# Row targets of the expert blocks in one VectorE operation, GpSimd's block loop written out, and the values of two batch rows in one product of the second attention

## The chip, the cores and the metric

The kernel runs on one core of a Trainium2 chip. The metric is the time of one execution on the device, in microseconds (us); lower is better. The core's engines work side by side and wait for one another through semaphores: TensorE (PE) multiplies matrices, VectorE (DVE) and ScalarE (ACT) work element by element, GpSimd (POOL) does some element work here and issues the indirect transfers, and SyncE (SP) issues most other transfers.

## The reference, cut to what matters

Two layers run over 128 batch rows of 64 tokens with 128 numbers each (8192 tokens), all in float32. Each layer is a cross attention with a gate and then a mixture of 8 experts of which every token uses 2. The parts that the change touches are the second attention (16 heads of 8) and the expert part of both layers:

```python
qh = (q @ wq + bq).reshape(b, -1, H, HD).transpose(0, 2, 1, 3)
kh = (k @ wk + bk).reshape(b, -1, H, HD).transpose(0, 2, 1, 3)
vh = (v @ wv + bv).reshape(b, -1, H, HD).transpose(0, 2, 1, 3)
scores = jax.nn.softmax(jnp.einsum('bhqd,bhkd->bhqk', qh, kh), axis=-1)
attn = jnp.einsum('bhqk,bhkd->bhqd', scores, vh)
...
h1 = jnp.einsum('th,eih->tei', x, w1)
h3 = jnp.einsum('th,eih->tei', x, w3)
y = jnp.einsum('tei,ehi->teh', jax.nn.silu(h1) * h3, w2)
out = jnp.einsum('te,teh->th', expert_w, y)
```

The first layer's experts have one hidden layer of 512 with gelu and biases; the second layer's (above) have 256 with gated silu.

## The kernel before, in words

The program runs in stages, one after the other: set-up and the first attention, with the router's work for the first experts beside it; the tables of the first experts; the blocks of the first experts (tag `m0`); a combine; the second attention (tag `a1`), again with routing beside it; the blocks of the second experts (tag `m1`); a combine.

**Expert blocks** (`expert_blocks`, called once a layer, `gated` for the second). Routing has scattered every token twice into `rows_dram`, sorted by expert, as a payload of 130 numbers: the 128 inputs, the row of `pairs_dram` to which the expert's answer belongs (column D), and the weight of the expert. The blocks are 71 (NB) pieces of 256 rows, each of one expert. For a block b:

- SP loads its rows (L1463, ring of 8 buffers) and its expert's weights (L1467).
- ACT splits the weights (L1528, `up_hi`) and the turned rows (L1548, `xT_hi`) into a rounded part, and DVE makes the rest (L1571 `up_lo`, L1581 `xT_lo`), so that PE can multiply in three passes (L1476 to L1478).
- In the gated stage ACT makes silu (L1534), DVE multiplies (L1578, `hidden`), PE multiplies back (L1512, `p_back`) and ACT writes the weighted answer, in two halves, to one of four `result` buffers (L1559). It first waits until the scatter that last read that buffer has landed.
- DVE makes `padding` (L1587): 0 for the rows of the block that are real, a very large number for those beyond its expert's last row.
- POOL adds `padding` and the row numbers that came with the rows into `targets` (L1612), and then issues two indirect transfers (L1615), one for each half of `result`, which scatter 128 rows each to `pairs_dram`. Rows with a target out of bounds are dropped.

Every engine walks the blocks with `over_blocks`: the first 16 and the last ones are written out, and 48 in the middle run in a hardware loop of 6 turns of 8 blocks. POOL's own order matters for what follows. In one turn it adds the targets of block c and then scatters block c-1:

```python
            if exists(c - 1):
                pool.wait_ge(targets_ready, c)
                pool.wait_ge(result_ready, 2 * c)
            if exists(c):
                pool.wait_ge(padding_ready, c + 1)
```

**Tables** (`make_tables`). A chain of small DVE operations turns the counts of the experts into `limits` and `starts` for the 71 blocks.

**Second attention** (`attention_1`). It works on 16 groups g of 512 tokens (8 batch rows), with 8 units u, one for each batch row. While the units of group g run, the inputs of group g+1 are prepared. In unit u PE makes the scores of a unit (L1839), turns the exponentials of an earlier one (L1848), multiplies with the values of a still earlier one (L1860), folds the heads (L1919), and then does one piece for the next group: turn rows (u=0), turn context rows (u=1), queries (u=2, L1882), keys (u=3, L1885), and values (u=4 and u=6, L1896). For the values ACT had copied the turned context into `ctxT` with every batch row twice (L1965, 128x1024), so that a product of one batch row fills 128 rows of the result, both halves alike; four products at u=4, four at u=6. After each four, ACT copies the pieces into `values` (L1997, four copies of 64x128). DVE takes the maximum and subtracts it (L2056, L2061), divides (L2069, L2076) and does the routing's small steps; POOL spreads the keys over heads (L2035) and scatters the routed rows (L413). Routing runs in rounds of two groups; from group 3 on an odd group turns and normalises the routed rows (L541, ACT L567, ACT L354 `r_xT`) and an even one has the router's products (L331) and the choice of experts on DVE. The routing's last steps and scatters run after the last group, and the blocks of the second experts start behind them.

Of the kernel before, what the change touches and what calls it, by code (L numbers as in the profile page):

```python
# [42 lines left out]
NOWHERE = 1 << 20  # L43
# [59 lines left out]
class StreamedRouting:  # L103
# [8 lines left out]
    def __init__(self, nc, sb, sem, p_turn, router, router_b, sum_eps, gates, gate_col, consts, rows_dram, tables,  # L112
# [13 lines left out]
        self.ids, self.stride = sb("r_ids", [P, T, 2], I32), sb("r_stride", [P, T, 2], I32)  # L126
        self.zero_ids = sb("r_zero_ids", [P, T, 2], I32)
# [144 lines left out]
    def make_tables(self, vec):  # L272
# [40 lines left out]
        step(v.tensor_tensor(self.tables["limits"][:], count_b, offset_b, ALU.subtract))  # L313
# [48 lines left out]
    def begin_on_pool(self, pool):  # L362
        T = self.TILES
        self.nc.gpsimd.memset(self.three_halves[:], 1.5).then_inc(self.const_done, 1)
        self.nc.gpsimd.iota(self.ids[:], pattern=[[P, T], [TOK, 2]], base=0, channel_multiplier=1).then_inc(self.const_done, 1)
        self.nc.gpsimd.iota(self.stride[:], pattern=[[0, T], [0, 2]], base=T * P, channel_multiplier=0).then_inc(self.const_done, 1)
        self.nc.gpsimd.iota(self.zero_ids[:], pattern=[[0, T], [0, 2]], base=0, channel_multiplier=0).then_inc(self.const_done, 1)
        self.nc.gpsimd.memset(self.one[:], 1.0).then_inc(self.const_done, 1)
        pool.wait_ge(self.const_done, 5)
# [17 lines left out]
    def number(self, pool, h):  # L387
# [5 lines left out]
        g.tensor_tensor(self.payload(h)[:].bitcast(I32)[:, :, :, D], self.ids[:], self.zero_ids[:], ALU.add).then_inc(self.numbered, 1)  # L393
# [24 lines left out]
class SecondRouting(StreamedRouting):  # L418
# [8 lines left out]
    def __init__(self, nc, sb, sem, p_turn, router, gates, gate_col, consts, rows_dram, tables, x_sb, stats, ident, ring):  # L427
# [9 lines left out]
        self.ids, self.stride = sb("r_ids", [P, T, 2], I32), sb("r_stride", [P, T, 2], I32)  # L437
        self.zero_ids = sb("r_zero_ids", [P, T, 2], I32)
# [138 lines left out]
    def begin_on_pool(self, pool):  # L577
        T, g = self.TILES, self.nc.gpsimd
        g.iota(self.ids[:], pattern=[[P, T], [TOK, 2]], base=0, channel_multiplier=1).then_inc(self.const_done, 1)
        g.iota(self.stride[:], pattern=[[0, T], [0, 2]], base=T * P, channel_multiplier=0).then_inc(self.const_done, 1)  # L580
        g.iota(self.zero_ids[:], pattern=[[0, T], [0, 2]], base=0, channel_multiplier=0).then_inc(self.const_done, 1)
        pool.wait_ge(self.const_done, 3)
# [756 lines left out]
def routing_constants(nc, sb, new_sem):  # L1339
# [12 lines left out]
    def on_pool(pool):  # L1352
        done = 0
        for name, (pattern, per_row) in counted.items():
# [3 lines left out]
            if name == "region":  # L1358
# [3 lines left out]
                continue  # L1362
            if name == "order":
# [20 lines left out]
def expert_blocks(nc, stack, new_sem, tag, gated, weights_dram, rows_dram, out_dram, tables, slot_id, ident, scratch_landed, bias_dram):  # L1384
# [43 lines left out]
    padding = [sb(f"padding{i}", [P, 2], I32) for i in range(4)]  # L1428
    padding_ready, targets_ready, result_ready = sem("padding_ready"), sem("targets_ready"), sem("result_ready")
# [135 lines left out]
    def _(vec):  # L1565
        def steps(b, i, q):
# [35 lines left out]
    def _(pool):  # L1602
        def steps(b, i, q):
            c = b - 1
            n, m, l = (i - 1) % RING, (i - 1) % 4, (i - 2) % 4
            if exists(c - 1):
                pool.wait_ge(targets_ready, c)
                pool.wait_ge(result_ready, 2 * c)
            if exists(c):
                pool.wait_ge(padding_ready, c + 1)  # L1610
                pool.wait_ge(rows_in[n], 16 * uses(i, q, -1))
                nc.gpsimd.tensor_tensor(targets[m][:], padding[m][:], rows[n][:].bitcast(I32)[:, :, D], ALU.add).then_inc(targets_ready, 1)  # L1612
            if exists(c - 1):
# [6 lines left out]
        over_blocks(pool, steps)  # L1620
# [73 lines left out]
def attention_1(nc, stack, new_sem, wq1, bq1, wk1, bk1, wv1, bv1, wo1, bo1, x_sb, ctx_sb, ident, gates, stats, mean, rstd, tmp,  # L1694
# [29 lines left out]
    xT, ctxT = sb("xT", [P, MT]), sb("ctxT", [P, GU, 2, S])  # L1724
# [18 lines left out]
    p_values = ps("p_values", [P, 4, 4 * 4 * DH1])  # L1743
# [84 lines left out]
    def _(pe):  # L1828
        def steps(g, j):
            nxt = exists(g + 1, NM)  # L1830
            for u in range(GU):
# [51 lines left out]
                if u == 3 and nxt:  # L1883
                    pe.wait_ge(queries_ready, 2 * (g + 2))
                    nc.tensor.matmul(p_turn[:], w_key[:], ctxT[:, :, 0, :], start=True, stop=True).then_inc(keys_made, 1)  # L1885
# [48 lines left out]
    def _(act):  # L1934
        def steps(g, j):
            nxt = exists(g + 1, NM)
            for u in range(GU):
# [23 lines left out]
                if u == 1 and nxt:  # L1961
                    act.wait_ge(ctx_turned, g + 2)
                    if exists(g, NM):
                        act.wait_ge(values_made, 2 * (g + 1))
                    nc.scalar.copy(ctxT[:], p_turn[:].rearrange("p (b s) -> p b s", s=S).unsqueeze(2)  # L1965
                                   .broadcast_to([P, GU, 2, S])).then_inc(ctxT_ready, 1)
# [18 lines left out]
                if u in (4, 6) and nxt:  # L1985

                    n = 2 * (g + 1) + (u - 4) // 2
                    act.wait_ge(values_made, n + 1)
                    if exists(g - 1, NM):
                        act.wait_ge(heads_made, GU * g)  # L1990
                    for jj in range(2):
# [147 lines left out]
```

## Time and profile before

| | |
|---|---|
| time, median of 3 runs | 2228.12 us (2225.82 to 2230.33) |
| the profiled execution: its time | 2230.52 us |
| its span in the profile | 2228.8 us |
| mean granted clock of PE over the span | 0.919 |
| PE busy | 1876.1 us (84%) |
| DVE busy | 1444.4 us (65%) |
| ACT busy | 1521.0 us (68%) |
| POOL busy | 1169.5 us (52%) |

The span is what the profile sees of the execution; the 1.7 us that the time has more lie around it. Positions in the program are given as microseconds from the start of the span. The busy shares are means over stages with different limits, so each stage is read by itself. The blocks of the first experts lie at about 1105 to 1366, the second attention at 1410 to 1962, the blocks of the second experts at 1968 to 2185.

### The profile page before, as it was taken

How to read it: one execution, taken by the hardware profiler on the slowest of the kernel's cores; microseconds unless marked ns; L12 is line 12 of the kernel's file. 1: busy time of each engine (PE TensorE's matmuls, PEld its weight loads, DVE VectorE, ACT ScalarE, POOL GpSimd, SP SyncE). 2: the span in 40 equal slices, each digit the busy share in tenths (PEclk: the TensorE clock that was granted, in tenths of full speed). 3: DMA queues.
4: the chain of work that ended last, by engine and by line, in shares of the span. 5: the costliest groups of instructions: out<-in, count | busy, mean ns of one | idle time of the engine just before them, and what ended most of it. 6: DMA issues, size and time to landing. Idle time of an engine off the chain costs nothing. (4 is left out here: it accounts for less than half of the span.)

```text
span 2228.8 us, 48333 instructions
## 1 busy us (share of the span) xinstructions
PE 1876.1 (84%) x14249; PEld 1721.3 (77%) x14249; DVE 1444.4 (65%) x3573; ACT 1521.0 (68%) x4582; POOL 1169.5 (52%) x1398
## 2 busy tenths in 40 slices
PE   2699999999999999996199993299999999459980
PEld 2599999999999999995199993167777777359980
DVE  3677778787887877875344444357777777546661
ACT  1488888888887888884088883267777665346760
POOL 2233334545463635455457776233466666648884
PEclk9699999999999999998599997599999999579995
DMA  9999910000000000000277775500000000157867
GB/s 205 167 165 164 160 22 10 12 8 16 5 17 2 21 3 17 5 16 16 71 245 229 226 227 146 158 1 1 7 20 21 19 19 22 41 175 233 241 186 228
DMA packets 197920, 197.72 MB, mean 89 GB/s; under 512 B 17886, under 2 KB 168821, under 8 KB 197568
## 3 DMA queue, kind: packets, MB, share of 16 engines
q1 hardware_dynamic: 163264, 152.72, 28.9%
q0 software_dynamic: 17664, 33.88, 4.6%
q10 hardware_dynamic: 16768, 8.39, 1.7%
q8 instruction: 108, 1.77, 0.3%
q14 instruction: 116, 0.95, 0.2%
HBM read 119.68 MB, written 81.28 MB: 90 GB/s over the span
## 5 line engine op out<-in xcount | busy, mean ns | idle before, releaser
L1215 POOL TENSOR_TENSOR a_probs<-a_exps,a_rsums 128x512 f32<-128x512 f32 x256 | 266.1, 1039 | 403.6 <-DVE a_rsums L1113 395.4
L1086 ACT ACTIVATE a_exps<-a_p_scores,a_negmax 128x128 f32<-128x128 f32 x1024 | 364.8, 378 | 1.5 <-DVE a_negmax L1117 1.5
L413 POOL DMA_INDIRECT rows_dram<-a_r_payload,a_r_slots x256 | 256.2, 1001 | 82.7 <-issue 55.7
L971 PE MATMUL a_p_scores<-a_kvT,a_queries 128*128 128x128 f32 x2048 | 272.0, 276 | 0.0
L971 PEld LDWEIGHTS a_p_scores<-a_kvT,a_queries 128*128 128x128 f32 x2048 | 252.9, 193 | 0.0
L2035 POOL TENSOR_TENSOR a_key_heads<-a_keys,a_head_mask 128x512 f32<-128x512 f32 x128 | 132.8, 1038 | 198.8 <-PE a_p_scores L1839 186.2
L1122 DVE TENSOR_TENSOR a_probsT_lo<-a_p_probsT,a_probsT_hi 128x512 fp32r<-128x512 f32 x256 | 177.1, 692 | 76.2 <-ACT a_probsT_hi L1071 74.7
L1086 ACT ACTIVATION_READ_ACCUMULATOR a_exps<-a_p_scores,a_negmax 128x1 f32 x1024 | 220.9, 216 | 0.0
L1117 DVE TENSOR_REDUCE a_negmax<-a_p_scores 128x4 f32<-128x512 f32 x256 | 174.7, 682 | 56.1 <-PE a_p_scores L971 50.3
L1071 ACT CAST a_probsT_hi<-a_p_probsT 128x512 fp32r<-128x512 f32 x256 | 151.4, 591 | 80.8 <-PE a_p_probsT L980 80.1
L1615 POOL DMA_INDIRECT pairs_dram<-m0x_result,m0x_targets x142 | 160.3, 1129 | 55.8 <-issue 53.6
L1129 DVE TENSOR_TENSOR a_attended_lo<-a_p_attended,a_attended_hi 128x512 fp32r<-128x512 f32 x256 | 177.0, 692 | 4.5 <-ACT a_attended_hi L1078 2.2
L1054 ACT COPY a_queries<-a_p_queries 128x512 f32<-128x512 f32 x256 | 157.5, 615 | 23.4 <-PE a_p_queries L930 23.4
L1078 ACT CAST a_attended_hi<-a_p_attended 128x512 fp32r<-128x512 f32 x256 | 151.0, 590 | 31.9 <-PE a_p_attended L930 6.9
L1615 POOL DMA_INDIRECT pairs_dram<-m1x_result,m1x_targets x142 | 147.1, 1036 | 33.5 <-issue 22.8
L928 PE MATMUL a_p_queries<-a_latT_hi,score_hi 128*128 128x256 f32 x512 | 149.6, 292 | 8.7 <-issue 5.6
L2056 DVE TENSOR_REDUCE a_negmax<-a_p_scores 128x8 f32<-128x512 f32 x128 | 88.5, 692 | 103.3 <-PE a_p_scores L1839 101.5
L980 PE MATMUL a_p_probsT<-ident,a_probs 128*128 128x128 f32 x1024 | 154.2, 273 | 0.0
L928 PE MATMUL a_p_proj<-a_attended_hi,value_hi 128*128 128x256 f32 x512 | 151.5, 296 | 0.7 <-DVE a_attended_lo L1129 0.7
L930 PE MATMUL a_p_queries<-a_latT_hi,score_lo 128*128 128x256 f32 x512 | 145.4, 284 | 0.0
L929 PE MATMUL a_p_queries<-a_latT_lo,score_hi 128*128 128x256 f32 x512 | 145.3, 284 | 0.0
L929 PE MATMUL a_p_proj<-a_attended_lo,value_hi 128*128 128x256 f32 x512 | 143.1, 280 | 0.0
(324 smaller groups left out, 5743.4 us busy)
## 6 DMA issues: line engine op xcount, KB each, us to landing
m0x_weights<-m_weights_dram SPq DMA_DIRECT2D x71, 514.0 KB
rows_dram<-a_blank SPq DMA_DIRECT2D x64, 520.0 KB, 11.6
m1x_weights<-m_weights_dram SPq DMA_DIRECT2D x71, 384.0 KB
m0x_rows<-rows_dram SPq DMA_DIRECT2D x71, 130.0 KB
m1x_rows<-rows_dram SPq DMA_DIRECT2D x71, 130.0 KB
m0c_pairs<-pairs_dram SPq DMA_DIRECT2D x32, 256.0 KB, 4.9
m1c_pairs<-pairs_dram SPq DMA_DIRECT2D x32, 256.0 KB, 6.0
ctx_sb<-in_ctx_dram ACTq DMA_DIRECT2D x8, 512.0 KB
```

Of the source, the lines that this page charges most:

```text
L413: pool.indirect_dma_start(out=self.rows_dram, out_offset=bass.IndirectOffsetOnAxis(ap=self.slots(h)[:, t, k:k + 1], axis=0), in_=self.payl ...
L928: nc.tensor.matmul(o, w_hi, m_hi, start=start, stop=False)
L929: nc.tensor.matmul(o, w_hi, m_lo, start=False, stop=False)
L971: last = nc.tensor.matmul(p_scores[u % 2][:, i, :], queries[:, 4 * half + i, b, :, :], kvT[j][:, b, :, :], start=True, stop=True)
L980: last = nc.tensor.transpose(p_probsT[u % 2][:, i * P:(i + 1) * P], probs[u % 2][:, i, :], ident[:])
L1054: nc.scalar.copy(queries[:, c, :, :, :].rearrange("p b h s -> p h b s"), p_queries[:]).then_inc(queries_ready, 1)
L1086: last = nc.scalar.activation(exps[u % 2][:, i, :], p_scores[u % 2][:, i, :], ACT.Exp, bias=negmax[u % 2][:, i:i + 1], accum_out=sums[u % ...
L1117: nc.vector.tensor_reduce(negmax[u % 2][:], p_scores[u % 2][:], AX.X, ALU.max, negate=True).then_inc(max_ready, 1)
L1122: nc.vector.tensor_tensor(probsT_lo[u % 2][:], p_probsT[u % 2][:], probsT_hi[u % 2][:].bitcast(F32), ALU.subtract).then_inc(probsT_lo_read ...
L1129: nc.vector.tensor_tensor(attended_lo[:, own, b, :], p_attended[:], attended_hi[:, own, b, :].bitcast(F32), ALU.subtract).then_inc(attende ...
L1215: nc.gpsimd.tensor_tensor(probs[us % 2][:], exps[us % 2][:], rsums[us % 2][:].unsqueeze(2).broadcast_to([P, 4, P]), ALU.mult).then_inc(pro ...
L1615: pool.indirect_dma_start(out=out_dram, out_offset=bass.IndirectOffsetOnAxis(ap=targets[l][:, h:h + 1], axis=0), in_=result[l][:, h, :], i ...
```

## The change

It has three parts. First, DVE makes `targets` itself, in one operation: the greater of (slot minus limit) and the row number, where slots and limits are scaled such that the difference is below zero for real rows and beyond the bounds for the others. Row numbers therefore travel as float32, and the tables have one operation more. POOL's addition goes, and so do the `padding` buffers. Second, POOL's blocks are all written out in the program instead of looped, and POOL waits only for the targets and results of the block that it scatters. Third, `ctxT` holds each batch row once, and one product takes two neighbouring batch rows (128 columns): four products at u=4 serve all 8 batch rows. ACT's copies stay at u=4 (even batch rows) and u=6 (odd ones).

```diff
@@ make_tables
-        step(v.tensor_tensor(self.tables["limits"][:], count_b, offset_b, ALU.subtract))
+        step(v.tensor_tensor(count_b, count_b, offset_b, ALU.subtract))
+        step(v.tensor_scalar(self.tables["limits"][:], count_b, -0.5, float(NOWHERE), ALU.add, ALU.mult))
@@ expert_blocks, VectorE
-                nc.vector.tensor_scalar(padding[m][:], slot_id[:], tables["limits"][:, bass.ds(b - 1, 1)], float(NOWHERE),
-                                        ALU.is_ge, ALU.mult).then_inc(padding_ready, 1)
+                vec.wait_ge(rows_in[(i - 1) % RING], 16 * uses(i, q, -1))
+                nc.vector.scalar_tensor_tensor(targets[m][:], slot_id[:], tables["limits"][:, bass.ds(b - 1, 1)], rows[(i - 1) % RING][:, :, D],
+                                               ALU.subtract, ALU.max).then_inc(targets_ready, 1)
@@ expert_blocks, GpSimd
-            c = b - 1
-            n, m, l = (i - 1) % RING, (i - 1) % 4, (i - 2) % 4
-            if exists(c - 1):
-                pool.wait_ge(targets_ready, c)
-                pool.wait_ge(result_ready, 2 * c)
+            c, l = b - 2, (i - 2) % 4
             if exists(c):
-                pool.wait_ge(padding_ready, c + 1)
-                pool.wait_ge(rows_in[n], 16 * uses(i, q, -1))
-                nc.gpsimd.tensor_tensor(targets[m][:], padding[m][:], rows[n][:].bitcast(I32)[:, :, D], ALU.add).then_inc(targets_ready, 1)
-            if exists(c - 1):
+                pool.wait_ge(targets_ready, c + 1)
+                pool.wait_ge(result_ready, 2 * (c + 1))
                 for h in range(2):
...
-        over_blocks(pool, steps)
+        for b in range(NB + 2):
+            steps(b, b % RING, b // RING)
@@ attention_1, TensorE
-                    if uv % 4 == 0:
-                        pe.wait_ge(values_ready, 4 * gv + uv // 2 + 2)
+                    if uv == 0:
+                        pe.wait_ge(values_ready, 2 * (gv + 1))
...
-                if u in (4, 6) and nxt:
-                    if u == 6 or exists(g, NM):
-                        pe.wait_ge(values_ready, 4 * (g + 1) + u - 4)
-                    for b in range(4):
-                        last = nc.tensor.matmul(p_values[:, b, :], ctxT[:, 2 * (u - 4) + b, :, :], w_value[:],
-                                                start=True, stop=True)
+                if u == 4 and nxt:
+                    if exists(g, NM):
+                        pe.wait_ge(values_ready, 2 * (g + 1))
+                    for k in range(GU // 2):
+                        last = nc.tensor.matmul(p_values[:, k, :], ctxT[:, 2 * k:2 * k + 2, :], w_value[:], start=True, stop=True)
@@ attention_1, ScalarE
-                    nc.scalar.copy(ctxT[:], p_turn[:].rearrange("p (b s) -> p b s", s=S).unsqueeze(2)
-                                   .broadcast_to([P, GU, 2, S])).then_inc(ctxT_ready, 1)
+                    nc.scalar.copy(ctxT[:], p_turn[:].rearrange("p (b s) -> p b s", s=S)).then_inc(ctxT_ready, 1)
...
-                            src = p_values[rows, :, cut].rearrange("p b (i jj d) -> p b i jj d", i=4, jj=2)[:, :, :, jj, :]
+                            src = p_values[odd * S:odd * S + S, :, half * S:half * S + S].rearrange("p k (i jj d) -> p k i jj d", i=4, jj=2)
```

How the program's order moves on POOL, at the start of the second experts' blocks; `targets` and `result` have four buffers each (0 to 3). Before:

```order
L1612 TENSOR_TENSOR m1x_targets0<-m1x_padding0,m1x_rows0 128x2
L1612 TENSOR_TENSOR m1x_targets1<-m1x_padding1,m1x_rows1 128x2
L1615 DMA pairs_dram<-m1x_result0,m1x_targets0 16384x128 x2
L1612 TENSOR_TENSOR m1x_targets2<-m1x_padding2,m1x_rows2 128x2
L1615 DMA pairs_dram<-m1x_result1,m1x_targets1 16384x128 x2
L1612 TENSOR_TENSOR m1x_targets3<-m1x_padding3,m1x_rows3 128x2
L1615 DMA pairs_dram<-m1x_result2,m1x_targets2 16384x128 x2
```

And in the changed kernel:

```order
L1618 DMA pairs_dram<-m1x_result0,m1x_targets0 16384x128 x2
L1618 DMA pairs_dram<-m1x_result1,m1x_targets1 16384x128 x2
L1618 DMA pairs_dram<-m1x_result2,m1x_targets2 16384x128 x2
L1618 DMA pairs_dram<-m1x_result3,m1x_targets3 16384x128 x2
L1618 DMA pairs_dram<-m1x_result0,m1x_targets0 16384x128 x2
```

POOL now has nothing but scatters, and those of a block stand behind no work for the next block. On DVE the operation on the targets keeps its place between `xT_lo` and `up_lo` and changes its form. Before:

```order
L1578 TENSOR_TENSOR m1x_hidden1<-m1x_silu1,m1x_p_up11 128x512
L1581 TENSOR_TENSOR m1x_xT_lo1<-m1x_p_x,m1x_xT_hi1 128x256
L1587 TENSOR_SCALAR m1x_padding0<-r_slot_id,limits 128x2
L1571 TENSOR_TENSOR m1x_up_lo1<-m1x_weights3,m1x_up_hi1 128x512
L1578 TENSOR_TENSOR m1x_hidden0<-m1x_silu0,m1x_p_up01 128x512
```

In the changed kernel:

```order
L1586 TENSOR_TENSOR m1x_hidden1<-m1x_silu1,m1x_p_up11 128x512
L1589 TENSOR_TENSOR m1x_xT_lo1<-m1x_p_x,m1x_xT_hi1 128x256
L1596 SCALAR_TENSOR_TENSOR m1x_targets0<-r_slot_id,limits,m1x_rows0 128x2
L1579 TENSOR_TENSOR m1x_up_lo1<-m1x_weights3,m1x_up_hi1 128x512
L1586 TENSOR_TENSOR m1x_hidden0<-m1x_silu0,m1x_p_up01 128x512
```

The operation reads the block's rows now, besides slots and limits. On PE the units u=4 to u=6 of the second attention's first group, before:

```order
L1896 MATMUL a1_p_values<-a1_w_value,a1_ctxT 128x128 x4
L1919 MATMUL a1_p_headsT<-a1_fold,a1_heads0 128x64
L1839 MATMUL a1_p_scores1<-a1_key_heads1,a1_queries0 128x512
L1848 MATMUL a1_p_expsT1<-ident,a1_exps3 128x128 x4
L1860 MATMUL a1_p_heads<-a1_values0,a1_expsT0 128x34 x4
L1919 MATMUL a1_p_headsT<-a1_fold,a1_heads1 128x64
L1839 MATMUL a1_p_scores0<-a1_key_heads0,a1_queries0 128x512
L1848 MATMUL a1_p_expsT0<-ident,a1_exps0 128x128 x4
L1860 MATMUL a1_p_heads<-a1_values0,a1_expsT1 128x34 x4
L1896 MATMUL a1_p_values<-a1_w_value,a1_ctxT 128x128 x4
L1919 MATMUL a1_p_headsT<-a1_fold,a1_heads0 128x64
```

In the changed kernel:

```order
L1900 MATMUL a1_p_values<-a1_w_value,a1_ctxT 128x128 x4
L1922 MATMUL a1_p_headsT<-a1_fold,a1_heads0 128x64
L1843 MATMUL a1_p_scores1<-a1_key_heads1,a1_queries0 128x512
L1852 MATMUL a1_p_expsT1<-ident,a1_exps3 128x128 x4
L1864 MATMUL a1_p_heads<-a1_values0,a1_expsT0 128x34 x4
L1922 MATMUL a1_p_headsT<-a1_fold,a1_heads1 128x64
L1843 MATMUL a1_p_scores0<-a1_key_heads0,a1_queries0 128x512
L1852 MATMUL a1_p_expsT0<-ident,a1_exps0 128x128 x4
L1864 MATMUL a1_p_heads<-a1_values0,a1_expsT1 128x34 x4
L1922 MATMUL a1_p_headsT<-a1_fold,a1_heads0 128x64
```

The second four products of the group are gone; all else on PE stands as it did. (Each of these float32 products is two instructions in the trace.)

## Rows read from the trace of the kernel before

**Rows 1.** Busy time by stretch: start:end, us, PE, PEld, DVE, ACT, POOL, PE clock, DMA share, GB/s

```profile
1150.00:1300.00 150.00, 150.00 (x1312) 150.00 (x1311) 74.76 (x175) 127.92 (x350) 109.23 (x132) 1.00 0.75 229
1488.80:1513.50 24.70, 24.61 (x166) 19.32 (x165) 17.03 (x46) 16.96 (x36) 9.50 (x10) 1.00 0.01 2
1631.30:1655.20 23.90, 21.86 (x148) 16.61 (x147) 22.08 (x64) 15.02 (x32) 15.34 (x15) 1.00 0.06 21
1681.00:1690.00 9.00, 9.00 (x57) 7.57 (x55) 3.29 (x9) 5.29 (x14) 4.66 (x6) 0.81 0.04 15
2000.00:2150.00 150.00, 144.59 (x1207) 141.08 (x1206) 101.67 (x220) 105.25 (x273) 124.10 (x165) 1.00 0.81 239
```

**Rows 2.** Groups of instructions on POOL, second experts' blocks (1970 to 2182)

```profile
L1615 POOL DMA_INDIRECT pairs_dram<-m1x_result,m1x_targets x142 | 147.1, 1036 | 33.5 <-issue 22.8 <-POOL m1x_targets L1612 5.2 <-ACT m1x_result L1559 4.1
L1612 POOL TENSOR_TENSOR m1x_targets<-m1x_padding,m1x_rows 128x2 int32<-128x2 int32 x71 | 15.7, 221 | 22.4 <-DVE m1x_padding L1587 18.8 <-ACT m1x_result L1559 2.8
```

**Rows 3.** Timeline of POOL, last blocks of m1: start, duration, in brackets the idle time ahead

```profile
2174.46 0.98 POOL L1615 DMA_INDIRECT pairs_dram<-m1x_result,m1x_targets  x1 [0.30 <-issue]
2175.45 0.21 POOL L1612 TENSOR_TENSOR m1x_targets<-m1x_padding,m1x_rows 128x2 int32<-128x2 int32 x1
2175.82 0.99 POOL L1615 DMA_INDIRECT pairs_dram<-m1x_result,m1x_targets  x1 [0.16 <-POOL m1x_targets L1612]
2177.12 0.97 POOL L1615 DMA_INDIRECT pairs_dram<-m1x_result,m1x_targets  x1 [0.30 <-issue]
2178.40 0.97 POOL L1615 DMA_INDIRECT pairs_dram<-m1x_result,m1x_targets  x1 [0.30 <-issue]
2179.68 0.97 POOL L1615 DMA_INDIRECT pairs_dram<-m1x_result,m1x_targets  x1 [0.30 <-issue]
```

**Rows 4.** Timeline of DVE and POOL, middle of m1

```profile
2067.15 0.69 DVE L1571 TENSOR_TENSOR m1x_up_lo<-m1x_weights,m1x_up_hi 128x512 fp32r<-128x512 f32 x1 [1.11 <-ACT m1x_up_hi L1528]
...
2067.43 1.25 POOL L1615 DMA_INDIRECT pairs_dram<-m1x_result,m1x_targets  x1 [0.30 <-issue]
```

**Rows 5.** Timeline of PE, ACT and POOL, start of m1

```profile
1979.41 1.06 PE L1512 MATMUL m1x_p_back<-m1x_weights,m1x_hidden 128*128 128x128 f32 x8
...
1980.51 0.63 ACT L1559 ACTIVATE m1x_result<-m1x_p_back,m1x_rows 128x128 f32<-128x128 f32 x2 [0.52 <-PE m1x_p_back L1512]
...
1983.67 0.20 POOL L1612 TENSOR_TENSOR m1x_targets<-m1x_padding,m1x_rows 128x2 int32<-128x2 int32 x1 [2.76 <-ACT m1x_result L1559]
...
1984.41 1.36 POOL L1615 DMA_INDIRECT pairs_dram<-m1x_result,m1x_targets  x1 [0.54 <-issue]
...
1992.13 1.06 PE L1512 MATMUL m1x_p_back<-m1x_weights,m1x_hidden 128*128 128x128 f32 x8
```

**Rows 6.** Waits of 2000 to 2150: engine, line, for what: us, times, longest

```profile
ACT m1x_result L1559 <- DMA pairs_dram<-m1x_result,m1x_targets: 35.6, 37, 1.7
```

**Rows 7.** Groups of instructions on PE and ACT, second attention (1410 to 1970)

```profile
L1896 PE MATMUL a_p_values<-a_w_value,a_ctxT 128*128 128x128 f32 x256 | 40.3, 306 | 1.0 <-ACT a_values L1997 1.0
...
L1965 ACT COPY a_ctxT<-a_p_turn 128x1024 f32<-128x1024 f32 x16 | 15.9, 997 | 1.2 <-PE a_p_turn L1878 1.2
...
L1960 ACT COPY a_xT<-a_p_turn 128x512 f32<-128x512 f32 x16 | 9.1, 569 | 1.2 <-PE a_p_turn L1873 1.2
```

**Rows 8.** Timeline, ahead of the second attention's first scores

```profile
1450.91 2.04 POOL L2035 TENSOR_TENSOR a_key_heads<-a_keys,a_head_mask 128x512 f32<-128x512 f32 x2 [12.33 <-ACT a_keys L1984]
...
1452.71 2.07 PE L1896 MATMUL a_p_values<-a_w_value,a_ctxT 128*128 128x128 f32 x8 [0.97 <-ACT a_values L1997]
...
1454.57 1.06 PE L1839 MATMUL a_p_scores<-a_key_heads,a_queries 128*128 128x512 f32 x1
```

**Rows 9.** Timeline of PE and ACT, units 6 and 7 of an odd group

```profile
1665.89 1.65 ACT L567 ACTIVATE a_r_payload<-x_sb,a_r_recentre,a_r_rstd 128x128 f32<-128x128 f32 x4
...
1668.29 0.63 PE L541 MATMUL a_p_turn<-ident,a_r_payload 128*128 128x128 f32 x4 [0.37 <-ACT a_r_xT L354]
```

**Rows 10.** Timeline of POOL, behind the second attention's last group

```profile
1920.62 0.97 POOL L413 DMA_INDIRECT rows_dram<-a_r_payload,a_r_slots  x1 [10.99 <-DVE a_r_payload L531]
```

More of the change, by code:

```diff
@@ L42 @@
 PW = D + 2
-NOWHERE = 1 << 20
+NOWHERE = 4 * TOK
 BLANK_ROWS = 8
@@ L392, in number @@
             pool.wait_ge(self.numbered, 2 * h)
-        g.tensor_tensor(self.payload(h)[:].bitcast(I32)[:, :, :, D], self.ids[:], self.zero_ids[:], ALU.add).then_inc(self.numbered, 1)
+        g.tensor_tensor(self.payload(h)[:, :, :, D], self.ids[:], self.zero_ids[:], ALU.add).then_inc(self.numbered, 1)
         pool.wait_ge(self.numbered, 2 * h + 1)
@@ L577, in begin_on_pool @@
     def begin_on_pool(self, pool):
[L578 to L582, printed above, removed]
+        self.number_rows(pool, 0)
     def payload_complete(self, pool, h):
@@ L1362, in on_pool @@
                 continue
+            if name == "slot_id":
+                nc.gpsimd.iota(numbers[:, 0:width], pattern=pattern, base=0, channel_multiplier=per_row).then_inc(step, 1)
+                pool.wait_ge(step, done + 1)
+                nc.gpsimd.tensor_scalar(names[name][:], numbers[:, 0:width], float(NOWHERE), None, ALU.mult).then_inc(step, 1)
+                done += 2
+                continue
             if name == "order":
@@ L1427, in expert_blocks @@
     targets = [sb(f"targets{i}", [P, 2], I32) for i in range(4)]
-    padding = [sb(f"padding{i}", [P, 2], I32) for i in range(4)]
-    padding_ready, targets_ready, result_ready = sem("padding_ready"), sem("targets_ready"), sem("result_ready")
+    targets_ready, result_ready = sem("targets_ready"), sem("result_ready")
     block = stack.enter_context(nc.Block())
@@ L1723, in attention_1 @@
     normed, ctx_rows = sb("normed", [P, TT, D]), sb("ctx_rows", [P, TT, D])
-    xT, ctxT = sb("xT", [P, MT]), sb("ctxT", [P, GU, 2, S])
+    xT, ctxT = sb("xT", [P, MT]), sb("ctxT", [P, GU, S])
     queries = [sb(f"queries{j}", [P, GU, 2, S]) for j in range(2)]
@@ L1742, in attention_1 @@
     p_turn = ps("p_turn", [P, MT])
-    p_values = ps("p_values", [P, 4, 4 * 4 * DH1])
+    p_values = ps("p_values", [P, GU // 2, P])
     with ExitStack() as setup:
@@ L1884, in steps @@
                     pe.wait_ge(queries_ready, 2 * (g + 2))
-                    nc.tensor.matmul(p_turn[:], w_key[:], ctxT[:, :, 0, :], start=True, stop=True).then_inc(keys_made, 1)
+                    nc.tensor.matmul(p_turn[:], w_key[:], ctxT[:], start=True, stop=True).then_inc(keys_made, 1)
                 front, back = round_at(g, 3), round_at(g, 4)
@@ L1985, in steps @@
                 if u in (4, 6) and nxt:
-                    n = 2 * (g + 1) + (u - 4) // 2
-                    act.wait_ge(values_made, n + 1)
+                    act.wait_ge(values_made, g + 2)
                     if exists(g - 1, NM):
                         act.wait_ge(heads_made, GU * g)
+                    odd = (u - 4) // 2
                     for jj in range(2):
@@ L1993, in steps @@
                         for half in range(2):
-                            cut = slice(half * S, half * S + S)
-                            src = p_values[rows, :, cut].rearrange("p b (i jj d) -> p b i jj d", i=4, jj=2)[:, :, :, jj, :]
+                            src = p_values[odd * S:odd * S + S, :, half * S:half * S + S].rearrange("p k (i jj d) -> p k i jj d", i=4, jj=2)
                             at = half * 2 * DH1 + jj * DH1
-                            last = nc.scalar.copy(values[1 - j][rows, 2 * (u - 4):2 * (u - 4) + 4, :, at:at + DH1], src)
-                            if half:
-                                last.then_inc(values_ready, 1)
+                            last = nc.scalar.copy(values[1 - j][rows, odd::2, :, at:at + DH1], src[:, :, :, jj, :])
+                    last.then_inc(values_ready, 1)
                 front, back = round_at(g, 3), round_at(g, 4)
```

23 lines of the change are left out of this document (14 added, 9 removed).

## The prediction

> **What bounds the kernel now.** I read the busy time by stretch first, because the change touches three stages with different limits. In the first experts' blocks (m0, the first of those rows) PE is busy 150.00 of 150.00 us [rows 1]: POOL waits there, and taking work from POOL cannot move them. In the second experts' blocks (m1, the last of them) PE is busy 144.59 of 150 and POOL 124.10 [rows 1], so the shares do not name the bound. The waits do: ACT's answers wait 37 times for a scatter to land, 35.6 us of 150 [rows 6]. POOL's timeline shows why: within a block it goes from addition to scatter to scatter with gaps of 0.16 and 0.30 us in which it waits for nothing that the profile shows [rows 3]. From the second scatter of one block to that of the next it is 2177.12 - 2174.46 = 2.66 us. When the ring of results was still empty, PE went through the same blocks in (1992.13 - 1979.41)/5 = 2.54 us [rows 5]. So POOL bounds m1, by about 0.12 us a block. In the second attention a group without routing has PE busy 24.61 of 24.70 us, and a stretch of the routed groups has DVE 22.08 of 23.90, PE 21.86 [rows 1]: PE bounds the first kind, PE and DVE by turns the second.
>
> **The change, part by part.** The sum is made against the profiled execution: 2230.5 us, span 2228.8, so 2.4 us above the median of 2228.1.
>
> *m1, steady.* Without the addition a block is two scatters back to back. The last two blocks' scatters show that pace: 2178.40 - 2177.12 and 2179.68 - 2178.40, 1.28 us each [rows 3], so 2.56 a block in place of 2.66: 0.10 x 71 = 7.1 us.
>
> *m1, held scatters.* The stage really takes (2180.65 - 1984.41)/71 = 2.764 us a block, from the first scatter's start [rows 5] to the last one's end [rows 3]. So 0.10 a block, 7.4 us in all, is something else. The mean scatter is 1036 ns [rows 2] against 0.97 to 0.99 undisturbed; 142 x 0.055 is 7.8. A lengthened one is shown: it starts 0.28 us after DVE's `up_lo`, takes 1.25 us, and the surplus ends about with that operation [rows 4]. If such a hold depends on where a scatter's start falls against `up_lo` (0.69 us out of some 2.55), POOL no longer bound moves out of it: with POOL at 2.56 and PE at 2.54 the two phases drift by hundredths a block, a scatter once held starts late and the next ones miss the window. Between 0 (as many holds as now) and 7.4 us (none) I take 5.
>
> The Trainium skill ("SBUF — State Buffer", section "Who interferes with whom") says that VectorE and GpSimd share a port pair as an exclusive lock, but infers that a `tensor_tensor` takes only its read side, while making descriptors needs its write side. By that `up_lo` would hold no scatter; the row, with 1.25 against 0.97 us, speaks against it. By the page the 5 us above would be nothing; the sum goes by the row.
>
> *m1, start.* The first answer is ready at 1980.51 + 0.63 = 1981.14, but the first scatter starts at 1984.41: POOL first wanted the second block's addition, at 1983.67 [rows 5]. Now it may start some 0.5 us after the answer (the idle gap at [rows 5] is 0.54, at [rows 10] from idle much alike), at 1981.7. That is worth up to 2.7 us if POOL stays behind PE throughout. With PE at 2.54 the last answer would come at 1981.14 + 70 x 2.54 = 2158.9, and two scatters later the stage ends at 2162; POOL's floor says 1981.7 + 71 x 2.56 = 2163.5. So the most that m1 can give is 2180.65 - 2163 = 17.5, and 7.1 + 5 + 2.7 = 14.8 is my term. The low end is 7.
>
> *What could eat it.* DVE's new operation stands where `padding` stood and works on two columns, as POOL's addition did in 0.21 us [rows 3]; I take the same for it; it waits for rows that were turned two blocks earlier. It reads two arrays from SBUF where `padding` read one, and may hold scatters for its own 0.2 us; I price that at under 1 us in all, as it is far shorter than `up_lo`. The DMA share rises from 0.81 [rows 1] to 0.81 x 2.76/2.56 = 0.87, still below the whole. The loop written out costs nothing that I can see, since the written-out last blocks of [rows 3] already keep 2.66; and if it saves something, that is in the 2.56.
>
> *m0.* PE covers everything until its last block; behind it POOL's last addition (0.21 + 0.16 us [rows 3]) leaves the tail: -0.4. The tables' added operation, once a layer, works on 71 columns, bounded by 0 and by the 0.69 us that DVE takes over 512 columns [rows 4]; it lies beside the queue of the routing's last scatters, which in the second layer are 32 at 1.28 us behind [rows 10] and which the blocks need as well: 0, and at most 0.7 for each layer if that cover were gone.
>
> *Second attention, groups without routing.* There PE is the bound. The second batch of four products goes: half of 40.3 us over 16 groups is 1.26 us each [rows 7], but that contains stretches at the slower clock and overlap with neighbours; I take 0.95. `ctxT` is written with 512 columns, so like `xT` in 0.57 us in place of 1.00 [rows 7], and what follows on ACT (queries, which PE's keys wait for) comes 0.43 earlier; I give it 0.25 of path, between 0 and 0.43. Three groups x 1.2 = 3.6.
>
> *Second attention, prologue.* Before the first scores PE waits 0.97 for ACT to clear the four results, then runs the second four for 1.86 us to 1454.57 [rows 8]. Spread keys for the first unit are there at about 1450.91 + 1.02 = 1451.9, so the scores can start near 1452: 2.6 us.
>
> *Second attention, routed groups.* From the middle of an even group to that of the next odd one DVE is busy nearly without a break (22.08 of 23.90 [rows 1]), so the products taken from PE in the even group's u=6 are covered by DVE: 0 to 0.95, I take 0. In the odd group's u=6 they are covered by ACT: normalising the routed rows takes 1.65 us from 1665.89, the copy to `r_xT` follows, and PE already waits 0.37 for it [rows 9]. PE would come 0.95 earlier and wait 0.95 more, but for some 0.15. With `ctxT`'s share I take 0.5 a pair of groups, six pairs and a bit: 3.1.
>
> So the second attention gives 3.6 + 2.6 + 3.1 = 9.3. It reaches the end: the routing's last scatters start behind DVE's last payload [rows 10] and run one after the other, and m1 begins behind them. Bounds: 4 (prologue and a little) and 20 (half of 40.3).
>
> Sum: -14.8 - 9.3 - 0.4 = -24.5, so 2206 for the profiled execution and 2203.6 for the median.
>
> **Rivals.** *The holds stay as they are, or take another form* (20%): POOL remains the bound at 2.56 + 0.10; for it speaks that phases are tied through the ring of four results, which keeps POOL and DVE in step. m1 gives 10 at best: 2208 to 2209.
>
> *PE bounds the whole second attention* (10%): then all 16 second batches count, up to 20 us; for it speaks PE's busy share in routed stretches (21.86 of 23.90), against it that DVE's is higher and that PE's wait at L541 has a releaser on ACT. Time 2193.
>
> *m1 does not follow POOL* (10%): ACT's waits for the scatters to land are set by the transfers themselves, not by their issue; for it speaks the DMA share of 0.81, against it that issue on POOL has no gaps but those 0.16 and 0.30. m1 then gives the start at most: 2216.
>
> *Slower: scatters locked to `up_lo`* (4%). Place: every block of m1. If the new period puts one scatter's start into `up_lo` in every block, and results, by the ring, keep DVE in that phase, each block costs up to 0.55 us more than 2.56 (the scatter of [rows 4] goes on as if it had started 0.14 us ahead of the operation's end, and 0.69 - 0.14 = 0.55): 3.11 x 71 = 220.8 us in place of 196.2, so +24.6, less 12.4 gained at the start and elsewhere: 2240. It decides from a mean hold of (196.2 - 181.8 + 12.4)/71 = 0.38 us a block, where all gains are gone. Against it: the holds are 0.10 a block now.
>
> *PE's clock.* Behind the router's narrow products the granted clock is 0.81 over 9 us [rows 1], a mean of its levels of 1.2 and 2.4 GHz, which loses 0.19 x 9 = 1.7 us of full work. Less work on PE could bring that into more places: some 1.7 us each, at most the odd groups' u=7 where its wait grows, 6 x 1.7 = 10 us: 2214. I give it 5%.
>
> **How the numbers follow.** Forecast 2203.5 with 51%; the rivals as given. The range takes 2193 (PE bounds all) and reaches over 2216 (m1 hardly moves): 2191 to 2219. A measurement tells some 0.2%, 4.5 us, from no change. Faster by more than that (below 2223.7): forecast, first three rivals, the clock, less a share for several at once: 0.91. Within it 0.05, slower 0.04.
>
> **What would show it.** In m1: POOL's rows without an addition, scatters 1.28 apart, the first at about 1981.7 (earlier by the 9 us that the attention gives), few above 1.1 us; PE busy 148 or more of 150; ACT's wait for landed scatters near nothing. In the attention: a group without routing at 23.5 us in place of 24.7, first scores 2.6 us earlier, routed pairs about 0.5 shorter, PE's wait at L541 near 1.2 us. The prediction is wrong if the period of m1 stays above 2.7, if scatters of 1.2 us and more become common, or if routed pairs lose more than 2 us each.

## The result, and the profile after

The changed kernel takes 2197.03 us (median of 4 runs, 2192.69 to 2201.37) against 2227.43 us of the kernel before in the same comparison. The ratio is 0.9862, with a 95% interval of 0.9848 to 0.9875: about 30 us, or 1.4%, faster. The forecast was 2203.5, within 2191 to 2219. The profiled execution took 2196.78 us, its span is 2195.0.

Busy time by stretch, in the second experts' blocks (m1) of the changed kernel: start and end, us, then PE, PE's weight loads, DVE, ACT, POOL, granted PE clock, DMA share, GB/s.

```profile
1980.00:2130.00 150.00, 150.00 (x1300) 150.00 (x1299) 106.55 (x237) 117.87 (x296) 113.44 (x117) 1.00 0.87 253
```

PE is now busy without a break, where it had 144.59 of 150 [rows 1], and the DMA share has gone from 0.81 to 0.87. POOL's group of scatters in that stage, and the waits of the same 150 us:

```profile
L1618 POOL DMA_INDIRECT pairs_dram<-m1x_result,m1x_targets x142 | 138.7, 976 | 64.1 <-issue 33.0 <-ACT m1x_result L1567 31.1
```

```profile
DVE m1x_up_lo L1579 <- ACT m1x_up_hi L1536: 42.7, 58, 0.9
ACT m1x_result L1567 <- PE m1x_p_back L1520: 29.8, 60, 0.6
```

The mean scatter has gone from 1036 ns [rows 2] to 976, and ACT's answers, which waited 35.6 us for scatters to land [rows 6], now wait for PE's products alone. Timeline at the start of the stage and some blocks later:

```profile
1964.27 0.63 ACT L1567 ACTIVATE m1x_result<-m1x_p_back,m1x_rows 128x128 f32<-128x128 f32 x2 [0.52 <-PE m1x_p_back L1520]
1965.76 1.21 POOL L1618 DMA_INDIRECT pairs_dram<-m1x_result,m1x_targets  x1 [20.08 <-ACT m1x_result L1567]
...
1986.26 1.06 PE L1520 MATMUL m1x_p_back<-m1x_weights,m1x_hidden 128*128 128x128 f32 x8
1986.60 0.97 POOL L1618 DMA_INDIRECT pairs_dram<-m1x_result,m1x_targets  x1 [0.30 <-issue]
1987.88 0.97 POOL L1618 DMA_INDIRECT pairs_dram<-m1x_result,m1x_targets  x1 [0.30 <-issue]
1988.80 1.05 PE L1520 MATMUL m1x_p_back<-m1x_weights,m1x_hidden 128*128 128x128 f32 x8
1989.16 0.97 POOL L1618 DMA_INDIRECT pairs_dram<-m1x_result,m1x_targets  x1 [0.30 <-issue]
```

The first scatter starts 1.49 us after the start of the first answer, in place of 3.90 [rows 5], and a block takes 2.54 us on PE and 2.56 on POOL: the two go side by side. From the start of the first answer to the end of the last scatter (2148.39) the stage takes 184.12 us; before it was 2180.65 - 1980.51 = 200.14 [rows 3, 5]. So m1 gave 16.0 us.

Timeline ahead of the second attention's first scores:

```profile
1451.84 2.04 POOL L2035 TENSOR_TENSOR a_key_heads<-a_keys,a_head_mask 128x512 f32<-128x512 f32 x2 [11.76 <-ACT a_keys L1986]
...
1452.94 1.15 PE L1843 MATMUL a_p_scores<-a_key_heads,a_queries 128*128 128x512 f32 x2 [0.27 <-POOL a_key_heads L2035]
```

The second four products and the wait ahead of them [rows 8] are gone; the first scores now wait for the first unit's keys. Measured from PE's first product in the attention's set-up (1436.71 before, 1438.06 after), they come after 14.88 us in place of 17.86, and m1's first answer after 526.2 in place of 543.8: the second attention with its tail gave 17.6 us. This is more than forecast, and part of it is PE's clock (below).

Units 6 and 7 of an odd group (g=7), the place of [rows 9]:

```profile
1657.16 0.88 ACT L1998 COPY a_values<-a_p_values 64x128 f32<-64x128 f32 x4
...
1658.07 1.65 ACT L574 ACTIVATE a_r_payload<-x_sb,a_r_recentre,a_r_rstd 128x128 f32<-128x128 f32 x4
1659.74 0.59 ACT L355 COPY a_r_xT<-a_p_turn 128x512 f32<-128x512 f32 x1
...
1660.47 0.63 PE L548 MATMUL a_p_turn<-ident,a_r_payload 128*128 128x128 f32 x4 [1.15 <-ACT a_r_xT L355]
```

PE comes earlier, and its wait for `r_xT` has grown from 0.37 [rows 9] to 1.15 us, as forecast (near 1.2). What ACT does in that time stands in a row: the copies of the odd rows' values, the normalising, the copy to `r_xT`.

### The profile page after: what moved, and what is told of

It is laid out like the page before. It is cut to its first block and busy times, and to the rows that moved or that the text cites. A ratio compares the mean times of both kernels' runs of the same rounds, so it can differ in the third digit from the quotient of the medians.

```text
span 2195.0 us, 47797 instructions
## 1 busy us (share of the span) xinstructions
PE 1847.5 (84%) x14121; PEld 1699.7 (77%) x14121; DVE 1430.1 (65%) x3575; ACT 1519.9 (69%) x4582; POOL 1119.1 (51%) x1258
## 5 line engine op out<-in xcount | busy, mean ns | idle before, releaser
L1618 POOL DMA_INDIRECT pairs_dram<-m0x_result,m0x_targets x142 | 146.8, 1034 | 118.1 <-ACT m0x_result L1567 63.6
L1618 POOL DMA_INDIRECT pairs_dram<-m1x_result,m1x_targets x142 | 138.7, 976 | 64.1 <-issue 33.0
L1864 PEld LDWEIGHTS a_p_heads<-a_values,a_expsT 128*128 128x128 f32 x1024 | 125.8, 194 | 24.4 <-issue 24.4
```

The costliest lines, as they stand in the source:

```text
L1618: pool.indirect_dma_start(out=out_dram, out_offset=bass.IndirectOffsetOnAxis(ap=targets[l][:, h:h + 1], axis=0), in_=result[l][:, h, :], i ...
```

## The experiments

The stage times below are taken from each run's timeline in the same way: the attention from PE's first product of its set-up to m1's first answer, m1 from the start of its first answer to the end of its last scatter. A scatter counts as held when it is longer than 1.05 us, and its surplus is what it takes beyond 0.975. A group's length is the time from its first scores to those of the next group. A slow stretch is a short piece of the attention in which PE's granted clock is 0.50 of full, its lower level: in the changed kernel an even group with one takes 28.66 us (group 8), one without 26.99 (group 6), so one costs 1.67.

| kernel | median us | ratio to before (95%) | attention | m1 | held, surplus us |
|---|---|---|---|---|---|
| before | 2227.43 | | 543.8 | 200.1 | 23, 7.5 |
| changed | 2197.03 | 0.9862 (0.9848 to 0.9875) | 526.2 | 184.1 | 2, 0.4 |
| e1: blocks only | 2213.35 | 0.9929 (0.9913 to 0.9946) | 540.2 | 183.9 | 1, 0.2 |
| e2: attention only | 2217.16 | 0.9948 (0.9932 to 0.9965) | 525.8 | 202.4 | 26, 8.6 |
| e3: written out only | 2230.32 | 1.0003 (0.9991 to 1.0014) | 543.8 | 204.5 | 32, 11.3 |
| e4: own block's addition | 2273.14 | 1.0197 (1.018 to 1.0214) | 540.6 | 244.3 | 28, 7.3 |
| e5: idle addition | 2214.86 | 0.9929 (0.9912 to 0.9945) | 527.5 | 198.2 | 23, 7.2 |
| e6: idle addition, up_lo split | 2208.27 | 0.99 (0.9884 to 0.9917) | 530.4 | 195.1 | 18, 3.1 |
| e7: spare products at u=6 | 2203.02 | 0.9873 (0.9856 to 0.9889) | 533.3 | 183.9 | 1, 0.2 |
| e8: odd values later | 2187.24 | 0.9805 (0.9788 to 0.9821) | 519.8 | 184.0 | 1, 0.2 |

The kernel before, run beside them, took 2229.28 us for e1 to e4 and 2230.29 for e5 to e8.

**e1 and e2: each half alone.** e1 has the changed `expert_blocks`, tables and row numbers with `attention_1` as before:

```diff
-    xT, ctxT = sb("xT", [P, MT]), sb("ctxT", [P, GU, S])
+    xT, ctxT = sb("xT", [P, MT]), sb("ctxT", [P, GU, 2, S])
...
-                if u == 4 and nxt:
+                if u in (4, 6) and nxt:
```

> The changed expert blocks with the second attention as before. Theory (POOL's pace, the holds and the first scatter's wait all go): from the first answer of the second experts' blocks to the last scatter's end about 184 us in place of 200.1, scatters 1.28 us apart with under 10 of 142 above 1.05 us, no scatter 2 us after the first answer; the second attention is as before; time about 16 us under before, near 2211. Rival (part of what the changed kernel gained there came from the earlier or calmer attention, or from the clock): under 12 us.

It is 15.9 us under before, m1 takes 183.9 us, one scatter is held. The theory holds; the blocks need nothing from the attention. e2 is the reverse, before with the changed `attention_1`.

> The changed second attention with the expert blocks as before. Theory (work taken from PE counts before the first scores and in groups 0 to 2, and little in the routed pairs; what is gained beyond 10 to 11 us comes from fewer stretches at the lower clock, about 1.7 us each, whose number varies between runs): from the first product of the attention's set-up to the second experts' first answer 10 to 11 us shorter than 543.8, and 1.7 us less for each such stretch fewer than before's six; time 2211 to 2218. Rival (products count on PE everywhere, 0.95 us in all 16 groups and more before the first scores): 18 us shorter however many such stretches there are; time near 2209. Second experts' blocks at 200 us from first answer to last scatter's end in either case.

It is 12.1 us under before. In its profile the attention is 18.0 us shorter, with two slow stretches in place of before's six: 4 x 1.67 = 6.7 us of this is the clock, 11.3 the change. That speaks for the theory. The profiled execution was the fastest of the four; the 12.1 of the medians leaves about 1 us for the clock. In the medians the halves add up to 28 us, the whole gave 30; the difference is within the intervals.

**e3: the loop alone.**

```diff
-        over_blocks(pool, steps)
+        for b in range(NB + 2):
+            steps(b, b % RING, b // RING)
```

> The kernel before with nothing but POOL's block loop written out, in its old order with the addition of the next block's targets. Theory (the loop costs nothing): second experts' blocks within 1 us of 200.1, time within 0.2% of before. Rival (the loop's waits on registers and its branches cost POOL 0.05 us or more a block): 48 looped blocks give 2.4 us or more, time 2225 or less.

No difference in time, so the loop cost nothing. The profiled m1 was 4.4 us longer, which missed the 1 us of the expectation; the held scatters' surplus explains 3.8 of them (11.3 against 7.5), and this differs between executions of the old order (7.5, 8.6 and 11.3 in before, e2 and e3).

**e4: no scatter behind work for the next block, addition on POOL.**

```diff
-            c = b - 1
+            c = b - 2
...
+                pool.wait_ge(padding_ready, c + 1)
...
+                pool.wait_ge(targets_ready, c + 1)
+                pool.wait_ge(result_ready, 2 * (c + 1))
                 for h in range(2):
```

> The kernel before with POOL's loop written out and the addition kept on POOL, but for the block that is scattered next, so that no scatter waits for work of the block behind it. Theory (pace and holds come from the addition's place between the scatters, and the order matters at the start alone): first scatter within 1 us of the first answer in place of 3.9, a block at 2.66 us undisturbed and still over 10 lengthened scatters; second experts' blocks 2 to 5 us shorter than 200.1, time 2222 to 2226. Rival (the wait for the next block's targets is what holds POOL): blocks 10 us shorter or more, time 2218 or less.

Both the theory and the rival fell: it is 44 us slower. The first scatter does start 1.49 us after the answer, but a block now takes 3.4 us. POOL in the middle of m1:

```profile
2062.80 0.22 POOL L1609 TENSOR_TENSOR m1x_targets<-m1x_padding,m1x_rows 128x2 int32<-128x2 int32 x1
2063.80 1.40 POOL L1613 DMA_INDIRECT pairs_dram<-m1x_result,m1x_targets  x1 [0.78 <-POOL m1x_targets L1609]
2065.50 0.97 POOL L1613 DMA_INDIRECT pairs_dram<-m1x_result,m1x_targets  x1 [0.30 <-issue]
2066.49 0.22 POOL L1609 TENSOR_TENSOR m1x_targets<-m1x_padding,m1x_rows 128x2 int32<-128x2 int32 x1
2067.48 0.99 POOL L1613 DMA_INDIRECT pairs_dram<-m1x_result,m1x_targets  x1 [0.77 <-POOL m1x_targets L1609]
```

Between an addition and the scatter that waits for it lie 0.77 us on POOL itself; when the scatter stood a block behind the addition that it needs, it was 0.16 [rows 3]. The old order, which looked like a needless wait, hid this latency. The addition had to leave POOL before the order could be made straight.

**e5 and e6: POOL's pace, and the held scatters.** In e5 an addition of the same size is put back into the changed kernel; nothing reads its sums.

```diff
                 pool.wait_ge(result_ready, 2 * (c + 1))
+                nc.gpsimd.tensor_tensor(idle_sums[:, b, :], slot_id[:], slot_id[:], ALU.add)
                 for h in range(2):
```

> The changed kernel with an addition of 128x2 put back on POOL ahead of each block's scatters, whose sums nobody reads (so no scatter waits for it). Theory (a block of 2.66 us makes POOL the bound, and with POOL the bound scatters fall into up_lo again): over 10 of 142 scatters above 1.05 us, second experts' blocks at 195 to 200 us from the first answer to the last scatter's end in place of 184.1, time 2208 to 2213. Rival (the holds came from something else that the change removed, such as the real addition's waits): pace alone, 7.1 us, blocks near 191, under 5 held scatters, time near 2204.

m1 goes back to 198.2 us, with 23 held scatters, as the theory says. (The time, 2214.86, is 2 us above the expected range; the kernel before, beside it, was 3 us slower than in the first comparison.) e6 has the same addition, and `up_lo` in two operations of half the width.

```diff
-                nc.vector.tensor_tensor(up_lo[1 - j][:], ...)
+                half = n_up // 2
+                for c in (0, half):
+                    last = nc.vector.tensor_tensor(up_lo[1 - j][:, c:c + half, :], ...)
+                last.then_inc(up_lo_ready, 1)
```

> The kernel with the idle addition and up_lo made in two operations of 256 columns in place of one of 512. Theory (a scatter that starts while up_lo runs is held until that operation ends): the surplus of the lengthened scatters falls to under half of that with the idle addition alone, none above about 1.25 us, second experts' blocks 3 us shorter or more. Rival (lengthened scatters come from the load on the transfers, not from this operation): surplus and longest scatter as with the idle addition alone.

All scatters of m1 in e5, then in e6 (number, shortest, median and longest in ns):

```profile
L1620 POOL DMA_INDIRECT pairs_dram<-m1x_result,m1x_targets x142: 973/994/1474, 1969.9 to 2165.6; - x142
```

```profile
L1624 POOL DMA_INDIRECT pairs_dram<-m1x_result,m1x_targets x142: 969/994/1207, 1969.3 to 2161.9; - x142
```

The addition costs POOL the same in both, the load on the transfers is the same (DMA share 0.84 and 0.85 from 1980 to 2130), and yet the surplus falls from 7.2 to 3.1 us, the longest scatter from 1474 to 1207 ns, and m1 by 3.1 us. (The medians differ by 6.6; what the rest is stays open.) The traces say the same scatter by scatter: all 23 held ones of e5, all 23 of before and all 18 of e6 start while `up_lo` runs, and of the 32 of e5 that start while `hidden` runs, as wide and as long (0.69 us) but with one of its two inputs in PSUM, none is held. So DVE's `up_lo` holds the scatters, and for as long as one operation of it lasts.

**e7: the products at u=6 put back on PE.**

```diff
+                if u == 6 and nxt and exists(g, NM):
+                    for k in range(GU // 2):
+                        nc.tensor.matmul(p_headsT[:, 256:256 + P], ctxT[:, 2 * k:2 * k + 2, :], w_value[:], start=True, stop=True)
```

> The changed kernel with four products of the same shape put back on PE at u=6 of groups 0 to 14, whose results are overwritten (ACT's work stays as changed). Theory (work at u=6 counts in groups 0 to 2 alone, and elsewhere DVE or ACT covers it): groups 1 and 2 back from 23.6 to about 24.5 us, odd routed groups within 0.2 of 28.23, even ones without a slow stretch within 0.4 of 26.99; attention 3 to 6 us longer apart from slow stretches. Rival (PE bounds all groups): 0.95 in each, 14 us. On the clock: if the products at u=6 set how many stretches are slow, there are four to six of them again, if not, about two.

First scores of groups 1 and 2 in the changed kernel, then in e7:

```profile
1474.22 1.08 PE L1843 MATMUL a_p_scores<-a_key_heads,a_queries 128*128 128x512 f32 x2
...
1497.82 1.08 PE L1843 MATMUL a_p_scores<-a_key_heads,a_queries 128*128 128x512 f32 x2
```

```profile
1474.84 1.08 PE L1843 MATMUL a_p_scores<-a_key_heads,a_queries 128*128 128x512 f32 x2
...
1499.33 1.08 PE L1843 MATMUL a_p_scores<-a_key_heads,a_queries 128*128 128x512 f32 x2
```

Group 1 takes 23.60 us without the products and 24.49 with them: 0.89 where PE is the bound. By the same rows of later groups, odd routed groups differ by 0.11 (28.23 and 28.34), even ones without a slow stretch by 0.29 (26.99 and 27.28). So DVE and ACT do cover that work where routing runs, though not the whole of it in the even groups. Over groups 0 to 14 this is about 5 us, within the expected 3 to 6 and far from the rival's 14. The medians of e7 and of the changed kernel, each against before (0.9873 and 0.9862), have intervals that overlap.

**e8: the copies out of the way.** The longer wait on PE at u=7 above suggested moving ACT's copies of the odd rows, for which nothing waits before the next group, behind the copy to `r_xT`:

```diff
-                if u in (4, 6) and nxt:
+                if u == 4 and nxt:
+                    take_values(0)
...
                     routing.take_turned(act, front, u - 6)
+                if u == 6 and nxt:
+                    take_values(1)
```

> The changed kernel with ACT's four copies of the odd rows' values moved behind the normalising and the copy to r_xT at u=6, which they stood ahead of. Theory (in the odd routed groups PE's wait at the routed rows' turn is set by ACT's chain at u=6, in which these copies take 0.88 us): the two units u=6 and u=7 together 0.5 to 0.9 us shorter in groups 3, 5, 7, 9, 11 and 13, 3 to 5 us in all, time near 2193. Rival (something else, DVE's steps, ends last there as well): under 0.2 us a group, time as the changed kernel's.

Units 6 and 7 of group 7 again:

```profile
1655.72 1.63 ACT L574 ACTIVATE a_r_payload<-x_sb,a_r_recentre,a_r_rstd 128x128 f32<-128x128 f32 x4
...
1657.26 0.56 ACT L355 COPY a_r_xT<-a_p_turn 128x512 f32<-128x512 f32 x1
1657.85 0.88 ACT L1996 COPY a_values<-a_p_values 64x128 f32<-64x128 f32 x4
1657.97 0.63 PE L548 MATMUL a_p_turn<-ident,a_r_payload 128*128 128x128 f32 x4
```

PE's wait is gone and the group takes 27.06 us in place of 28.23, 1.17 less where 0.5 to 0.9 was expected for the two units; the cause is as expected, the size was too low. The kernel takes 2187.24 us, 0.9805 of before: faster than both, with intervals that do not touch. Whether the same move would have helped the kernel before, where PE waited only 0.37 us there [rows 9], no run tests.

## Why the prediction was right, step by step

**m1.** The pace, the holds and the start were forecast at 7.1 + 5 + 2.7 = 14.8 us; it was 16.0. e5 takes the first two back together, 14.1; with the pace at 7.1, as [rows 3] gave it, 7.0 are left for the holds, near the upper bound of 7.4. The start gave 3.90 - 1.49 = 2.4. The sum of these is 16.5, half a microsecond over the measured. The reason given for the holds, that POOL leaves the phase in which it is hit when it is no longer the bound, is borne out by e5, with POOL the bound again: scatters that start while `up_lo` runs are 36 of 142 before, 15 in the changed kernel, 37 in e5. That `up_lo` is the holder was read from one pair of rows; e6 shows it. The Trainium skill ("SBUF — State Buffer", section "Who interferes with whom") infers that a `tensor_tensor` leaves descriptor generation alone, from which the prediction took that `up_lo` would hold no scatter; here the measurement speaks against that, 7.2 us of surplus against 3.1 when the operation is halved. The same section says that a VectorE instruction with two inputs in SBUF contends with a GpSimd instruction that reads SBUF. The prediction passed over that: `up_lo` has two and is the one that holds; whether it is the scatter's reading of `targets` that is held, no run separates. That the loop was worth nothing holds (e3). DVE's new operation took 0.21 us and holds no scatters to speak of (0.4 us of surplus in all). The rivals of holds that stay, of transfers that set the pace and of scatters locked to `up_lo` are out.

**m0.** From its first load to its last scatter's end the stage went from 259.81 to 259.53 us, 0.3 for the 0.4 forecast. With the same blocks as before e2 has 258.7, so a step of that size can't be told from the difference between executions.

**Second attention.** Forecast 9.3, measured 17.6 in the profiled executions; here the size was off, by one term and by the clock. The prologue's term, 2.6, measured 3.0. Groups 1 and 2 gave 1.17 each for the 1.2 forecast: e7 gives 0.89 of it to the products, and the rest, 0.28, is left for `ctxT`. Group 0 gave 1.15 in e2, where it begins at the lower clock as it did before. Routed groups were the mis-sized term. Odd groups gave 0.36 each and even ones 0.56, compared without slow stretches, so 0.92 a pair in place of 0.5; group 3 gave nothing (27.47 and 27.60), so five odd and six even ones make 5.1 in place of 3.1. The cover of the even group's products by DVE was taken as whole and was two thirds (0.29 of 0.89 counts, e7). By e7 the products gave 0.40 a pair where 0.15 was taken, and 0.52 is left for `ctxT` where some 0.35 was: 0.25 in an odd group and 0.27 in an even one, as much as in groups 1 and 2. No run has `ctxT` alone. The terms as measured, 3.0 + 3.5 + 5.1, make 11.6 of work.

**The clock.** The rest is what the prediction had only as a loss. In this stretch of the changed kernel (group 8) the granted clock is below one again, beside the same stretch of a group that is spared (group 10):

```profile
1677.10:1683.10 6.00, 6.00 (x35) 4.86 (x35) 2.48 (x7) 3.00 (x9) 2.40 (x3) 0.72 0.08 25
1734.00:1740.00 6.00, 6.00 (x45) 4.95 (x44) 3.93 (x12) 3.74 (x11) 2.81 (x4) 1.00 0.08 25
```

Both follow the router's narrow products of an even group; 0.72 over 6 us is 1.7 us lost. Counted over the groups where one lengthens a unit of the attention, the profiles of kernels with the old attention have 6, 4, 6 and 4 such stretches (before, e1, e3, e4), those with the changed one 3, 2, 3 and 4 (changed, e2, e5, e6), e7 has 4 and e8 has 3. Three fewer in the profiled execution are about 5 us of its 17.6. Group 0 adds 0.8: it takes 21.28 us against 22.07 in e2, because PE is at full clock from its first scores on (first line, changed kernel), where it is at the lower one in e2 as it was before (second line, kernel before):

```profile
1453.00:1455.00 2.00, 2.00 (x8) 1.03 (x8) 0.77 (x2) 1.94 (x8) 1.72 (x2) 1.00 0.00 0
1454.60:1456.40 1.80, 1.80 (x4) 0.66 (x4) 0.00 (x0) 1.54 (x5) 0.00 (x0) 0.50 0.00 0
```

That leaves about 11.5 for the work itself, against 9.3 forecast; in e2, with four stretches fewer, 11.3 are left. So some 6 us of the profiled gain are the clock, which no term of the sum held as a gain: that part is luck. In the medians it is less: 30.4 less m1's 16.0 and 11.5 leaves about 3.

The count moved against the rival, in which less work on PE brings more slow stretches. Yet one of the changed kernel's three falls where the rival put it, behind PE's longer wait for `r_xT` at u=7 of an odd group (group 3), and e6 has one there too, behind a wait of the same 1.33 us:

```profile
1548.34 0.87 PE L548 MATMUL a_p_turn<-ident,a_r_payload 128*128 128x128 f32 x4 [1.33 <-ACT a_r_xT L355]
```

```profile
1549.00:1552.00 3.00, 3.00 (x11) 1.86 (x9) 1.00 (x2) 0.99 (x3) 0.99 (x1) 0.50 0.02 5
```

Why the changed attention has fewer stays open: e7 puts the products back at u=6 and has 4, but e6, without them, has 4 as well. From group 6 to 14 the rows have a pattern. With the old attention every even group from 8 (before, e3) or 10 (e1, e4) on is hit; with the changed one it is 8 and 14 (changed) or 6 and 12 (e2, e5, e6, e8), with two even groups spared between; e7 has 6, 10 and 12. A pair of groups that is hit lasts 57.8 us with the old attention, 57.3 in e7 and 56.9 with the changed one. The Trainium skill ("TensorE: Matmul & The Clock Gate", section "What's actually happening") says that what watches PE behind the clock gate is free-running and doesn't reset when a kernel starts; by that the length of a group would decide which groups are hit. The pattern fits, but no run changes a group's length alone.

## What to carry to other kernels

Where an engine that is little used by its busy share has fixed gaps between its instructions, read its period between equal instructions, not its share: here 0.10 us a block on GpSimd was worth twice its own price, since an engine that trails also runs into its neighbour's operations. Before a wait is called needless, ask what latency it hides: the addition one block ahead looked like a detour and saved 0.6 us a block. And when work is taken from an engine that then waits, look at what the releasing engine does just before: the copies that e8 moved cost 1.2 us in each odd routed group, for nothing that was needed then.

## What the runs showed of the hardware

An indirect transfer on GpSimd that waits for GpSimd's own addition starts 0.77 us after it (e4); one that doesn't starts after 0.16 us, behind another such transfer after 0.30 [rows 3]. A VectorE operation of 0.69 us with two inputs in SBUF holds an indirect GpSimd transfer that starts while it runs, by up to some 0.5 us (1474 against 973 ns, e5); in operations of half the width it holds it by up to some 0.24 us (1207 ns, e6). An equally long one with one input in PSUM holds none of the 32 that start while it runs (e5).
